# Layer-norm statistics of a vision tower moved from VectorE to ScalarE

## The diff under test

VectorE no longer takes statistics. ScalarE sums each row while it copies it: for the second norm as it copies h1 out of PSUM (four copies of 192 columns instead of two of 384), for the first norm by a copy of h0 into xn, whose values aren't used. From the sums it makes the negative mean, and the same divided by the root of 192; then a pass of Square with that bias and with scale 1/root(192), summed over the row, gives the variance. GpSimd no longer negates the mean. The first norm's statistics stand on ScalarE in slot 21 behind the copy of xc, the second's in slot 3 behind the residual and ahead of the convolution's tanh.

```diff
+ROOT_D = D ** 0.5
...
-            def norm_stats(c, i, src, src_sem):
...
-                for tt in range(TT):
-                    last = v.bn_stats(stats[i][:, tt, :], src[:, tt, :])
-                last.then_inc(st_sem, 1)
-
-                dve.wait_ge(st_sem, c + 1)
-                dve.sem_inc(s_stats_seen, 1)
-                for tt in range(TT):
-                    last = v.bn_aggr(mv[i][:, tt, :], stats[i][:, tt, :])
-                last.then_inc(mv_sem, 1)
...
+            def spread_out(c, i, src):
+
+                act.wait_ge(s_sum[i], c + 1)
+                wait(act, [s_rs1, s_rs2][i], c)
+                f(mean_part[i][:], total[i][:], ACT.Copy, scale=-1.0 / (D * ROOT_D))
+                f(neg_mean[i][:], total[i][:], ACT.Copy, scale=-1.0 / D).then_inc(s_mean[i], 1)
+                act.wait_ge(s_mean[i], c + 1)
+                for tt in range(TT):
+                    last = f(xn[i][:, tt, :], src[:, tt, :], ACT.Square, bias=mean_part[i][:, tt:tt + 1],
+                             scale=1.0 / ROOT_D, accum_out=square[i][:, tt:tt + 1])
+                last.then_inc(s_square[i], 1)
+
+            def sum_first(c, src):
+
+                act.wait_ge(s_h0_ready, c + 1)
+                wait(act, s_xl[0], c)
+                for tt in range(TT):
+                    last = f(xn[0][:, tt, :], src[:, tt, :], ACT.Copy, accum_out=total[0][:, tt:tt + 1])
+                last.then_inc(s_sum[0], 1)
...
             def residual(c):
                 act.wait_ge(s_po_done, c + 1)
                 act.wait_ge(s_out_stored, c * 16 + 1)
-                for i in range(2):
-                    last = f(h1[:, 2 * i:2 * i + 2, :], bank_pair(i), ACT.Copy)
-                last.then_inc(s_h1_ready, 1)
+                wait(act, s_xl[1], c)
+                for tt in range(TT):
+                    f(h1[:, tt, :], tok_tile(2, tt), ACT.Copy, accum_out=total[1][:, tt:tt + 1])\
+                        .then_inc(s_h1_part if tt + 1 < TT else s_h1_ready, 1)
+                act.wait_ge(s_h1_ready, c + 1)
+                act.sem_inc(s_sum[1], 1)
...
                 if post and slot == ACT_AT["residual"]:
                     residual(i - 1)
+                    spread_out(i - 1, 1, h1)
+                if pre and slot == ACT_AT["stats1"]:
+                    sum_first(i + 2, h0[par])
+                    spread_out(i + 2, 0, h0[par])
...
             def inv_std(c, i):
 
-                mv_sem, ve_sem, nm_sem, pow_sem, rs_sem = [(s_mv1, s_ve1, s_nm1, s_pow1, s_rs1),
-                                                           (s_mv2, s_ve2, s_nm2, s_pow2, s_rs2)][i]
-                pool.wait_ge(mv_sem, c + 1)
-                g.tensor_tensor(vare[i][:], mv[i][:, :, 1], ln_eps[:], ALU.add).then_inc(ve_sem, 1)
-                g.tensor_tensor(neg_mean[i][:], mv[i][:, :, 0], minus_one[:], ALU.mult).then_inc(nm_sem, 1)
+                ve_sem, pow_sem, rs_sem = [(s_ve1, s_pow1, s_rs1), (s_ve2, s_pow2, s_rs2)][i]
+                pool.wait_ge(s_square[i], c + 1)
+                g.tensor_tensor(vare[i][:], square[i][:], ln_eps[:], ALU.add).then_inc(ve_sem, 1)
```

More of the change, by code:

```diff
@@ L79 @@
 ACT_AT = dict(copy1=0, x_evac=2, conv_tanh=3, scale_x=(9, 10), xc_high=4, z_evac=5, norm_apply2=5, copy2=7, gate_tanh=8, scores=9,
-              delta_evac=8, bc_high=7, bc_mid=8, cw_rows=11, lift_x=(11, 12), shift_x=(13, 14), xc_copy=21, residual=3, finish=23, relu=18, abs=19,
+              delta_evac=8, bc_high=7, bc_mid=8, cw_rows=11, lift_x=(11, 12), shift_x=(13, 14), xc_copy=21, residual=3, finish=23, stats1=21, relu=18, abs=19,
               exp=20, ln=20, norm_apply1=22)
-DVE_AT = dict(mixer_out=1, conv=3, conv_gate=4, stats2=4, xc_low=5, z_gate=6, route_groups=9,
-              route_experts=9, bc_rest=7, route_weights=10, bc_parts=9, steps=22, embed_out=21, stats1=21,
+DVE_AT = dict(mixer_out=1, conv=3, conv_gate=4, xc_low=5, z_gate=6, route_groups=9,
+              route_experts=9, bc_rest=7, route_weights=10, bc_parts=9, steps=22, embed_out=21,
               step_inputs=22)
@@ L139, in build @@
         ln_eps = sb("ln_eps", [P, TT])
-        minus_one = sb("minus_one", [P, TT])
         warm = sb("warm", [P, 1])
@@ L147, in build @@
         h0b = sb("h0b", [P, TT, D])
-        stats = [sb(f"stats{i}", [P, TT, 6]) for i in range(2)]
-        mv = [sb(f"mv{i}", [P, TT, 2]) for i in range(2)]
+        total = [sb(f"total{i}", [P, TT]) for i in range(2)]
+        square = [sb(f"square{i}", [P, TT]) for i in range(2)]
+        mean_part = [sb(f"mean_part{i}", [P, TT]) for i in range(2)]
         vare = [sb(f"vare{i}", [P, TT]) for i in range(2)]
@@ L259, in build @@
         s_h0_ready = sem("h0_ready")
-        s_stats_seen = sem("stats_seen")
-        s_st1 = sem("st1")
-        s_mv1 = sem("mv1")
+        s_sum = [sem(f"sum{i}") for i in range(2)]
+        s_square = [sem(f"square{i}") for i in range(2)]
         s_ve1 = sem("ve1")
-        s_nm1 = sem("nm1")
-        s_nm2 = sem("nm2")
+        s_mean = [sem(f"mean{i}") for i in range(2)]
         s_pow1 = sem("pow1")
@@ L326, in build @@
         s_h1_ready = sem("h1_ready")
-        s_st2 = sem("st2")
-        s_mv2 = sem("mv2")
+        s_h1_part = sem("h1_part")
         s_ve2 = sem("ve2")
@@ L915, in norm_apply @@
                 act.wait_ge([s_rs1, s_rs2][i], c + 1)
-                wait(act, s_xl[i], c)
                 for tt in range(TT):
@@ L1125, in body @@
                     if not post and u == LATE - 1:
+                        sum_first(1, h0[1])
+                        spread_out(1, 0, h0[1])
                         norm_apply(1, 0, h0[1])
@@ L1149, in _ @@
             f(a_neg[:], a_log[:], ACT.Exp).then_inc(s_avec_exp, 1)
+            sum_first(0, h0[0])
+            spread_out(0, 0, h0[0])
             norm_apply(0, 0, h0[0])
@@ L1171, in _ @@
             residual(c)
+            spread_out(c, 1, h1)
             norm_apply(c, 1, h1)
@@ L1209, in embed_out @@
                 last.then_inc(s_h0_ready, 1)
-            def norm_stats(c, i, src, src_sem):
-                st_sem, mv_sem = [(s_st1, s_mv1), (s_st2, s_mv2)][i]
-                dve.wait_ge(src_sem, c + 1)
-                for tt in range(TT):
-                    last = v.bn_stats(stats[i][:, tt, :], src[:, tt, :])
-                last.then_inc(st_sem, 1)
-                dve.wait_ge(st_sem, c + 1)
-                dve.sem_inc(s_stats_seen, 1)
-                for tt in range(TT):
-                    last = v.bn_aggr(mv[i][:, tt, :], stats[i][:, tt, :])
-                last.then_inc(mv_sem, 1)
             def conv(c):
@@ L1385, in misc @@
                     conv_gate(i + 1, 1 - par)
-                if post and slot == DVE_AT["stats2"]:
-                    norm_stats(i - 1, 1, h1, s_h1_ready)
                 if pre and slot == DVE_AT["xc_low"]:
@@ L1410, in misc @@
                     embed_out(i + 2, par)
-                if pre and slot == DVE_AT["stats1"]:
-                    norm_stats(i + 2, 0, h0[par], s_h0_ready)
             def in_peak_local():
@@ L1519, in body @@
                         embed_out(1, 1)
-                        norm_stats(1, 0, h0[1], s_h0_ready)
                     for slot in slots_of(u, post):
@@ L1531, in _ @@
             v.memset(ln_eps[:], LN_EPS)
-            v.memset(minus_one[:], -1.0)
             v.memset(neg_half[:], -0.5).then_inc(s_act_in, 1)
@@ L1574, in _ @@
             embed_out(0, 0)
-            norm_stats(0, 0, h0[0], s_h0_ready)
             in_peak_local()
@@ L1593, in _ @@
             mixer_out(c, 1)
-            norm_stats(c, 1, h1, s_h1_ready)
             route_groups(c)
@@ L1616, in inv_std @@
                 pool.wait_ge(pow_sem, c + 1)
-                pool.wait_ge(nm_sem, c + 1)
                 g.tensor_tensor(shift[i][:], neg_mean[i][:], rstd[i][:], ALU.mult).then_inc(rs_sem, 1)
```

## The computation

```python
def _layernorm(x, axis=-1, eps=1e-05):
    m = jnp.mean(x, axis=axis, keepdims=True)
    v = jnp.var(x, axis=axis, keepdims=True)
    return (x - m) / jnp.sqrt(v + eps)

h = tok(x)                     # quantized patch embedding, 4096 tokens x 192
h = h + mixer(_layernorm(h))   # in-projection, convolution, selective scan over 16 states, gate, out-projection
h = h + experts(_layernorm(h)) # 8 experts, top 2 of the top 2 groups, and a shared one
...
def step(h, t_in):             # the scan in the mixer
    dt, b_t, c_t, x_t = t_in
    A_bar = jnp.exp(dt[:, :, None] * A[None, :, :])
    h = A_bar * h + dt[:, :, None] * b_t[:, None, :] * x_t[:, :, None]
    y_t = jnp.sum(h * c_t[:, None, :], axis=-1)
```

## The kernel as it stood

| | before |
|---|---|
| median time | 782.21 us (782.04 to 782.67) |
| profiled execution, time | 781.55 us |
| profiled execution, span | 779.8 us |
| VectorE (DVE) busy | 614.5 us, 79% |
| TensorE (PE) busy | 599.2 us, 77% |
| GpSimd (POOL) busy | 584.7 us, 75% |
| ScalarE (ACT) busy | 485.2 us, 62% |
| shares of the chain that ended last | PE 38%, issue 20%, POOL 17%, DVE 13%, ACT 8% |

### One profiled run, no edit

How to read it: one execution, slowest core, us unless ns; L and a number is a source line. 1 busy time by engine, 2 the same in 40 slices (tenths; PEclk the granted TensorE clock), 3 DMA queues, 4 the chain that set the end, 5 groups by cost and what they waited for, 6 DMA issues and landing times.

```text
span 779.8 us, 11209 instructions
## 1 busy us (share of the span) xinstructions
PE 599.2 (77%) x3082; PEld 340.5 (44%) x3082; DVE 614.5 (79%) x986; ACT 485.2 (62%) x736; POOL 584.7 (75%) x499
## 2 busy tenths in 40 slices
PE   2443354878987799679977998689978985998497
PEld 2212112434653366326642564246533653465255
DVE  6878277889888997989898988898988888894142
ACT  3376589677577857777678765875777574341321
POOL 0105698788988899689969897889788988996122
PEclk9655555888999999989997999999987996799699
DMA  8323313324623362336432444234223322430021
GB/s 333 131 79 117 96 49 117 131 85 138 217 66 105 115 219 82 102 91 228 122 102 89 160 155 139 71 123 126 101 88 137 135 83 100 137 130 25 0 83 47
DMA packets 43041, 90.68 MB, mean 116 GB/s; under 512 B 5584, under 2 KB 28496, under 8 KB 41840
## 3 DMA queue, kind: packets, MB, share of 16 engines
q1 hardware_dynamic: 42992, 90.18, 34.4%
HBM read 85.57 MB, written 3.54 MB: 114 GB/s over the span
## 4 chain that ended last, share of the span: by engine, by line
PE 38%; issue 20%; POOL 17%; DVE 13%; ACT 8%; DMA 2%; SPq 1%; POOLq 1%; DVEq 0%; ACTq 0%
PE pf L552 9%; POOL hc L1645 9%; PE pg L552 7%; PE pf L795 6%; POOL work L1664 4%; PE pf L633 3%; PE pf L713 2%; PE pg L681 2%; POOL ya L1653 2%; PE pb L668 2%; PE pf L728 2%; DVE pb L1292 2%; DMA cg<-c_home 1%; ACT xn L918 1%; PE pf L726 1%
## 5 line engine op out<-in xcount | busy, mean ns | idle before, releaser
L1300 DVE TENSOR_TENSOR_SCAN hs<-decay,pb 128x512 f32<-128x512 f32 x192 | 234.4, 1221 | 43.2 <-ACT decay L1024 10.8
L1645 POOL TENSOR_TENSOR hc<-hs,cg 128x512 f32<-128x512 f32 x168 | 219.0, 1304 | 41.9 <-DVE hs L1300 34.5
L1653 POOL TENSOR_TENSOR ya<-ya,hc 128x512 f32<-128x512 f32 x144 | 183.5, 1275 | 11.3
L795 PE MATMUL pf<-w,work 128*128 128x192 f32 x576 | 107.7, 331 | 5.2 <-POOL work L1664 5.1
L1664 POOL TENSOR_TENSOR work<-work,cwg 128x512 f32<-128x512 f32 x64 | 81.4, 1273 | 32.1 <-DMA cwg<-cw_home 18.5
L1292 DVE TENSOR_TENSOR pb<-pb,ut 128x512 f32<-128x512 f32 x128 | 87.8, 686 | 20.1 <-PE pb L668 16.1
L795 PEld LDWEIGHTS pf<-w,work 128*128 128x128 f32 x576 | 96.6, 191 | 15.9 <-POOL work L1664 8.4
L1021 ACT ACTIVATE decay<-dt,a_neg 128x504 f32<-128x504 f32 x128 | 89.9, 705 | 5.0 <-DVE hs L1300 3.3
L552 PE MATMUL pf<-x_parts,w_hi 128*128 128x512 f16 x240 | 75.7, 430 | 8.8 <-DVE work L1377 5.1
L668 PE MATMUL pb<-bc,sel 96*128 96x512 bf16 x128 | 55.3, 433 | 30.3 <-DVE hs L1300 26.9
L1061 ACT ACTIVATE work<-pf,half_unscale 128x512 f32<-128x512 f32 x40 | 27.5, 687 | 69.7 <-PE pf L552 69.4
(11 more groups left out here) (216 smaller groups left out, 1168.3 us busy)
## 6 DMA issues: line engine op xcount, KB each, us to landing
cg<-c_home SPq DMA_DIRECT2D x64, 512.0 KB, 3.6
cg<-c_home SPq DMA_DIRECT2D x128, 128.0 KB, 3.8
cwg<-cw_home SPq DMA_DIRECT2D x32, 512.0 KB, 3.9
xs<-in_x_dram SPq DMA_DIRECT2D x7, 1536.0 KB, 7.4
out_dram<-h SPq DMA_DIRECT2D x8, 384.0 KB, 2.9
work<-in_w_dram SPq DMA_DIRECT2D x2, 1152.0 KB, 11.1
xs<-in_x_dram SPq DMA_DIRECT2D x2, 768.0 KB, 5.8
w<-in_w_dram SPq DMA_DIRECT2D x1, 864.0 KB, 13.9
```

Of the source, the lines that this page charges most:

```text
L795: last = mm(tok_tile(2, tt), eh[k % EH_RING][:, tt * P:(tt + 1) * P], w2[:, e, :], start=False, stop=(k == EX - 1), skip_group_check=True)
L1300: v.tensor_tensor_scan(hs[u % H_RING], decay[u % A_RING], b[:], 0.0, ALU.mult, ALU.add).then_inc(s_h_ready, 1)
L1645: g.tensor_tensor(dst, hs[u % H_RING], cg[slot][:, j, :], ALU.mult).then_inc(s_hc_ready, 1)
L1653: g.tensor_tensor(ya[:, j, :], ya[:, j, :], hc[j], ALU.add).then_inc(s_y_added, 1)
```

## Expected

The chain of waits through ScalarE's added work, at the seam and behind the output projection, was taken to bound the kernel. Seams, second place and ends, 14 + 12 + 4 = 30 us, gave 812 us, between 798 and 829.

## Timing with the edit

Slower: a run takes 2.8% more time than it did.

The kernel takes 804.32 us (median of 4 runs, 801.47 to 806.87) against 782.12 us before. The ratio is 1.0282, with a 95% interval of 1.0246 to 1.0318: 22 us slower. The profiled execution took 806.87 us, the slowest of the four, and its span is 805.1 us. So the traces of the two kernels differ by 25.3 us and the medians by 22.

A forecast was written before the change was run, and what follows sets the result against it.

The forecast's parts named there:

- Slower, by a few per cent, at two places: Whole kernel, at the seam and behind the output projection: slower 0.91, within 0.2% 0.03, faster by over 0.2% 0.06.
- The seam: Between chunks, first normalization: ScalarE's sums and squares make the normalized rows 2 us late, seven times, 14 us.
- Behind the output projection: Tanh of the convolution 3.4 us later, less 1.7 that VectorE saves; net 1.8 us in six and a half chunks, 12 us.
- the relief at the seam: Between chunks: the forecast's 2 us per seam subtracts nothing for the statistics VectorE no longer takes.
- The way to a faster kernel: VectorE's shed 3.4 us per chunk bounds it, decay rings absorb ScalarE's delay: 755 us at best, 769 with half; faster 0.06.
- The reason given for the second place: Behind the output projection: summing copies, small operations and squares stand ahead of the tanh, 3.4 us later; VectorE's gate waits.
- The ends: Start and end of the kernel, where nothing overlaps: the same trade costs 2.6 and 1.6 us, 4 in the sum.

## Review

### Why the forecast was right, and where a step of it missed

The main cause of the 22 us is the pass of squares, four of them for each norm, in two stretches where the chunk waits for ScalarE. With the squares of both norms left out, and everything else of the change kept, the kernel took 777.45 us, 0.5% less than before the change; with those of the second norm alone left out it took 790.2 us. By their ratios the two steps from 804 to 777 us are 13 us each. In the traces the first step makes the six stretches from the gate product to the delta projection 11.0 us shorter, and the second makes the seven seams between chunks 11.0 us shorter. The rest of the change (sums in the copies, small operations, VectorE's relief) is worth the 0.5% by which the kernel without squares is faster.

**Slower, by a few per cent, at two places.** The forecast was 812 us, from 798 to 829, with slower at 0.91; it came to 804.32. With the first norm's statistics alone on ScalarE the kernel took 794.56 us, with the second's alone 790.42: 12.7 and 7.7 us by their ratios, which add up to nearly the whole. Both places were named: the seam between two chunks, where the first norm stands, and the stretch behind the output projection, where the second stands.

**The seam: said 2 us at each of seven, 14 in all.** The forecast counted 1.86 us for four summing copies and 1.86 for four squares. The squares took 1.8, the copies 1.5. The normalized rows start 7.4 us after h0 (the embedding, as VectorE begins to write it) in six of seven seams (9.2 in the first). Before, they started between 4.6 and 8.4 us after it: 5.8 in the seam that the forecast read, but 7.0 and 7.3 in two others, where the change added only 0.4 and 0.1. Over the seven seams the rows lost 8.8 us and the next gate products 8.9. The term was too large by 5 us, for two reasons. In the seam that was read the rows came 1.6 us later and not 2.1, mostly because the copies are shorter; seven of these are 11 us. And one seam was taken for all, with the wait that ended last there misread: the forecast hung the rows on VectorE's statistics, but these were done before GpSimd took them up. GpSimd first had a product of its own to finish:

```profile
386.10 0.38 DVE L1221 BATCH_NORM_AGGREGATE mv<-stats 128x2 f32<-128x6 f32 x4 [0.16 <-DVE stats L1215]
386.55 1.27 POOL L1645 TENSOR_TENSOR hc<-hs,cg 128x512 f32<-128x512 f32 x1
387.78 0.20 POOL L1612 TENSOR_TENSOR vare<-mv,ln_eps 128x4 f32<-128x4 f32 x1
```

The statistics lay ready for 1.3 us here. In the seven seams it was 4.0, 1.8, 1.3, 1.3, 2.1, 1.2 and 0.1 us, and the rows came 0.7, 0.4, 1.6, 1.6, 0.1, 1.6 and 2.8 us later after the change: where GpSimd had been late anyway, much of ScalarE's added time was hidden.

**Behind the output projection: said 3.4 us for the tanh, less 1.7 that VectorE saves, 12 us in all.** The tanh came 2.9 us later (3.63 against 0.75 us behind the first copy), because four copies with sums out of PSUM take 1.4 us and not 1.86. The relief of VectorE is worth what was said: with VectorE taking its old statistics too, for nobody, the step from tanh to delta projection grew by 1.56 us, and the kernel by 11 us to 817.23 (3 of them at the start). From the gate product to the delta projection (the first matmuls on the convolution's output) the six stretches grew by 1.1 to 2.0 us, 8.9 in all; 1.6 of these came ahead of ScalarE's copies of h1, the sum behind the output projection, which the forecast did not have.

**That the relief at the seam is worth nothing** held as well: in that same kernel the seam kept its length.

**The way to a faster kernel,** that VectorE bounds it and that the rings of decays absorb ScalarE's delay, did not come. VectorE's idle time in front of its scans that ended with a decay of ScalarE's went from 18.1 to 42.6 us; the groups of the scan by form, before and after:

```profile
L1300 DVE TENSOR_TENSOR_SCAN hs<-decay,pb 128x512 f32<-128x512 f32 x192 | 234.4, 1221 | 43.2 <-ACT decay L1024 10.8 <-ACT decay L1021 7.3 <-POOL hc L1645 1.2
L1316 DVE TENSOR_TENSOR_SCAN hs<-decay,pb 128x512 f32<-128x512 f32 x192 | 234.3, 1220 | 64.9 <-ACT decay L1038 21.9 <-ACT decay L1041 20.7 <-POOL hc L1650 1.5
```

**The reason given for the second place was half right.** The forecast put the cost on the tanh standing behind the squares. With the squares moved behind the tanh the kernel still took 802.35 us. The tanh was 2 us earlier, but the decay and the rounding of xc behind it were late instead. From the residual's copies of h1 to the second norm's rows ScalarE has pauses of at most 0.23 us in the changed kernel, in each of these six stretches; the added work counts wherever it stands in that run. The page "Perfetto Trace Analysis" of the Trainium skill, section "Tensor Engine Instruction (MATMUL, LD_WEIGHTS)", notes that ScalarE's queue is strictly first in, first out; the trace agrees, as no decay passed a square in any of these kernels.

**The ends: said 2.6 us at the start and 1.6 at the finish. This step missed at the start.** There the norm's rows do start 2.5 us later (23.27 instead of 20.74), and so does the first projection's output (33.32 instead of 30.86). But the convolution starts at 35.45, against 35.48 before: VectorE was in a reduction of 4.9 us over the experts' weights, which ended then in both kernels. So the trade at the start cost nothing, and the first seam even came 0.9 us earlier: VectorE's work is on the path at the start. With its old statistics put back beside the new ones the first seam came 3.0 us later. The finish, from the last gate product on, cost 1.1 us.

**What the forecast left out: 6.8 us in the routing and the experts,** where the change touches nothing. TensorE is busy there for nearly the whole stretch, and its granted clock was lower in most chunks. These windows run from the routing weights' rows to the next h0, first of the kernel before, then of the kernel after (us, then busy us and instructions of TensorE, its weight loads, VectorE, ScalarE and GpSimd, granted clock, share and rate of the DMA):

```profile
429.90:464.10 34.20, 34.03 (x195) 22.52 (x195) 30.55 (x39) 23.43 (x33) 32.01 (x27) 1.00 0.54 177
348.50:383.60 35.10, 34.78 (x195) 22.80 (x195) 30.95 (x39) 23.26 (x31) 32.90 (x27) 0.97 0.52 172
```

```profile
357.20:393.30 36.10, 35.32 (x196) 23.00 (x196) 31.41 (x40) 23.38 (x31) 34.32 (x29) 0.95 0.51 168
528.80:565.80 37.00, 36.83 (x195) 23.48 (x196) 30.92 (x40) 23.38 (x32) 34.87 (x29) 0.92 0.38 122
```

The same 195 or so matmuls take 34.0 us at 1.00 and 36.8 at 0.92. The six windows have clocks of 0.92 to 1.00 before and 0.92 to 0.96 after, and take 212.1 us before and 218.2 after. Of these 6.1 us TensorE's busy time makes 5.1 (210.7 to 215.8) and its idle time 1.0. The clock isn't the whole of it, though: with the squares moved behind the tanh the windows took 216.2 us, but TensorE was busy for 211.8 of them, and with all squares left out 216.5 and 212.5, in a kernel that was faster than before. What the changed kernels have in common is more work of GpSimd in these windows: 206.9 us in the change, 206.6 and 205.6 in those two, 197.6 before. In the windows from 348.50 before and 357.20 after, which are the same chunk's, it runs 27 and 29 instructions. So part of the 6 us may be products of the scan that came late and now stand here; no run separates this from the clock, each kernel has one trace, and the cause stays open. That the total came out near the forecast is in part luck: in the traces the seam, the second place and the ends came to 18.5 us instead of 30, and this stretch added 6.8 that the forecast had put at nothing without a reason.

### What to carry to other kernels

An engine that is busy two thirds of the time can still be the one that everything waits for in a short stretch. Before work is moved to it, look at its rows in that very stretch: if it runs there without a pause, or if its idle time is a wait for the result of the work itself, added time goes nearly whole into the kernel's. Here 1.8 us of squares less made each of six stretches 1.8 us shorter, and moving them gave 0.8. Look as well at what else makes the next engine late: a stretch in which GpSimd came late by itself hid part of the work. The page "Perfetto Trace Analysis" of the Trainium skill, section "Optimizing Scalar/DVE Operations", says that moving work to ScalarE may make sense when VectorE is saturated. VectorE was the busiest engine here at 79%, and the traded work still went the wrong way: VectorE's busy time fell by 20.8 us, 2.6 per chunk, and what it gave up at the seam was worth nothing, while ScalarE took on 53.0 us, 6.6 per chunk. The copies with sums by themselves cost nothing that shows: 777.45 us with them and without the squares. But that kernel computes no variance at all; whether sums on ScalarE with the variance made elsewhere are a good trade was not run.

### What the runs showed of the hardware that was not expected

A square of 192 columns with its accumulator read costs no more than a plain normalizing activation of that size: four squares, which start every 0.44 us, take 1.8 us, and four plain ones 1.86. A copy with a sum starts every 0.35 us out of SBUF and every 0.31 out of PSUM.

In most seams the change also costs TensorE its clock. It idles 2.5 us for GpSimd's product, which stands behind the late shift, and then the last pair of y goes at half speed. The timelines of the same four matmuls before and after:

```profile
390.67 1.98 PE L681 MATMUL pg<-hc,ident 128*128 128x512 f32 x4 [0.41 <-POOL hc L1645]
```

```profile
401.90 3.61 PE L679 MATMUL pg<-hc,ident 128*128 128x512 f32 x4 [2.50 <-POOL hc L1650]
```

The windows around them, first before and then after, in the columns of the windows above:

```profile
390.60:392.70 2.10, 2.03 (x5) 0.87 (x6) 1.97 (x3) 2.07 (x5) 0.41 (x2) 1.00 0.00 0
```

```profile
401.90:405.50 3.60, 3.60 (x5) 1.43 (x6) 1.22 (x1) 3.42 (x7) 1.95 (x2) 0.54 0.00 0
```

The granted clock is 0.54 of 2.4 GHz in that window, so close to the lower level of 1.2 GHz, against 1.00 before. The transposes of the low parts start 1.0 us after GpSimd has these ready (405.19 and 406.22), as the slow matmuls and the transposes of the high parts stand ahead of them; before it was 0.06 us (393.95 and 394.01). Little of it shows in the gate product: from the normalized rows to it this seam takes 7.41 us instead of 6.98, and the seven together 52.1 both times. Over the whole seam the granted clock is 1.00 in six of seven before, 0.82 to 0.89 in six of seven after, and 0.97 to 1.00 in all of them with the squares left out.
